# End of a graph in an edge-message kernel: the accumulators' add moves to GpSimd, the normalised write to ScalarE

## The edit

The add of the two accumulators goes from VectorE (L896) to GpSimd, in front of the scaling, and the scaling moves from piece 6 to piece 7 of the next graph. The write of the normalised result goes from VectorE (L908) to ScalarE, as an activation with a scale and a bias; VectorE forms the bias (128x1). The first chunk of a graph accumulates into buffers 2 and 3, and the second chunk goes from them to buffers 0 and 1, for which VectorE waits until GpSimd has added the old ones. GpSimd's loop starts one graph later, with the second graph written out ahead of it.

```diff
                     .then_inc(s_sd, 1)
 
             def finish_deviation(b):
-                act.wait_ge(s_fin, 3 * b + 3)
+                act.wait_ge(s_fin, 2 * b + 2)
                 nc.scalar.activation(fsd[:, 0:1], fmv[:, 1:2], ACT.Sqrt, bias=eps_c[:, 0:1]).then_inc(s_fsd, 1)
+
+            def finish_result(b):
+                act.wait_ge(s_nm, b + 1)
+                nc.scalar.activation(x_all[:, bass.ds(b, 1), :].rearrange("p g n -> p (g n)"), fin[:, 2, :],
+                                     ACT.Identity, bias=fnm[:, 0:1], scale=fsd[:, 1:2]).then_inc(s_res, 1)
...
                     deviation(g, c)
                     if c == 5 and not first:
                         finish_deviation(b - 1)
+                    if c == CHUNKS - 1 and not first:
+                        finish_result(b - 1)
...
-            def scale(b):
-                pool.wait_ge(s_fin, 3 * b + 1)
+            def scale(b, first):
+                pool.wait_ge(s_acc, (b + 1) * P)
+                nc.gpsimd.tensor_tensor(fin[:, 0, :], acc[:, 0, :], acc[:, 1, :], ALU.add).then_inc(s_gam, 1)
+                pool.wait_ge(s_gam, 3 * b + 1)
                 nc.gpsimd.tensor_tensor(fin[:, 1, :], fin[:, 0, :], gammaB[:, :], ALU.mult).then_inc(s_gam, 1)
-                pool.wait_ge(s_gam, 2 * b + 1)
+                if not first:
+                    pool.wait_ge(s_res, b)
+                pool.wait_ge(s_gam, 3 * b + 2)
                 nc.gpsimd.tensor_tensor(fin[:, 2, :], fin[:, 1, :],
                                         x_all[:, bass.ds(b, 1), :].rearrange("p g n -> p (g n)"), ALU.add)\
                     .then_inc(s_gam, 1)
...
-            SCALE_AT = 6
+            SCALE_AT = 7
...
-            with pool.Fori(1, GRAPHS) as b:
+            def graph(b, second):
...
                     if h == SCALE_AT:
-                        scale(b - 1)
+                        scale(b - 1, second)
+
+            graph(1, True)
+            with pool.Fori(2, GRAPHS) as b:
+                graph(b, False)
...
             def finish(b, k):
                 if k == 0:
-                    dve.wait_ge(s_acc, (b + 1) * P)
-                    nc.vector.tensor_tensor(fin[:, 0, :], acc[:, 0, :], acc[:, 1, :], ALU.add).then_inc(s_fin, 1)
+                    dve.wait_ge(s_gam, 3 * b + 3)
+                    nc.vector.bn_stats(fst[:, :], fin[:, 2, :]).then_inc(s_fin, 1)
                 if k == 1:
-                    dve.wait_ge(s_gam, 2 * b + 2)
-                    nc.vector.bn_stats(fst[:, :], fin[:, 2, :]).then_inc(s_fin, 1)
+                    nc.vector.bn_aggr(fmv[:, :], fst[:, :]).then_inc(s_fin, 1)
                 if k == 2:
-                    nc.vector.bn_aggr(fmv[:, :], fst[:, :]).then_inc(s_fin, 1)
-                if k == 3:
                     dve.wait_ge(s_fsd, b + 1)
                     nc.vector.reciprocal(fsd[:, 1:2], fsd[:, 0:1]).then_inc(s_frd, 1)
-                if k == 4:
+                if k == 3:
                     dve.wait_ge(s_frd, b + 1)
-
-                    nc.vector.tensor_scalar(x_all[:, bass.ds(b, 1), :].rearrange("p g n -> p (g n)"), fin[:, 2, :],
-                                            fmv[:, 0:1], fsd[:, 1:2], ALU.subtract, ALU.mult).then_inc(s_res, 1)
-
-            s_frd = sem("finish_inverted")
-            FINISH = {0: 0, 3: 1, 4: 2, 6: 3, 7: 4}
-
-            FINISH_AFTER = 3
+                    nc.vector.scalar_tensor_tensor(out=fnm[:, :], in0=fmv[:, 0:1], scalar=-1.0, in1=fsd[:, 1:2],
+                                                   op0=ALU.mult, op1=ALU.mult).then_inc(s_nm, 1)
+
+            FINISH = {(2, 3): 0, (3, 3): 1, (5, 3): 2, (5, 9): 3}
...
                         else:
-                            if c == 0 and m == 2 and not first:
-                                dve.wait_ge(s_fin, 3 * b - 2)
-                            if c in FINISH and FINISH[c] == 2 and m == FINISH_AFTER and not first:
-                                dve.wait_ge(s_fin, 3 * b - 1)
-
+                            if c == 1 and m == 0 and not first:
+                                dve.wait_ge(s_gam, 3 * b - 2)
+
+                            if FINISH.get((c, m)) == 1 and not first:
+                                dve.wait_ge(s_fin, 2 * b - 1)
                             dve.wait_ge(s_acc, b * P + c * J + m - 1)
-                            a = acc[:, m % 2, :]
-                            before = acc[:, m, :] if c == 0 and m < 4 else a
+                            a = acc[:, m % 2 + (2 if c == 0 else 0), :]
+                            before = acc[:, 2 + m, :] if c == 1 and m < 2 else a
                             nc.vector.scalar_tensor_tensor(out=a, in0=z_of(c, m), scalar=wt[:, slot, m:m + 1],
                                                            in1=before, op0=ALU.mult, op1=ALU.add).then_inc(s_acc, 1)
-                        if c in FINISH and m == (0 if FINISH[c] == 0 else FINISH_AFTER) and not first:
-                            finish(b - 1, FINISH[c])
+                        if (c, m) in FINISH and not first:
+                            finish(b - 1, FINISH[c, m])
```

More of the change, by code:

```diff
@@ L112, in graph_layers_kernel @@
         fsd = sb("fsd", [P, 2])
+        fnm = sb("fnm", [P, 1])
         psum = ctx.enter_context(nc.psum_tensor("psum", [P, 8, 512], F32))
@@ L199, in graph_layers_kernel @@
         s_fin = sem("finish_step")
+        s_frd = sem("finish_inverted")
+        s_nm = sem("finish_shift_ready")
         s_gam = sem("scaled_and_residual_added")
@@ L622, in _ @@
             finish_deviation(GRAPHS - 1)
+            finish_result(GRAPHS - 1)
         @block.gpsimd
@@ L730, in _ @@
                 weigh((GRAPHS - 1) * CHUNKS + c, GRAPHS - 1, c, False)
-            scale(GRAPHS - 1)
+            scale(GRAPHS - 1, False)
         @block.vector
@@ L957, in _ @@
             edge_graph(GRAPHS - 1, False, True)
-            for k in range(5):
-                if k == 2:
-                    dve.wait_ge(s_fin, 3 * GRAPHS - 1)
+            for k in range(4):
+                if k == 1:
+                    dve.wait_ge(s_fin, 2 * GRAPHS - 1)
                 finish(GRAPHS - 1, k)
```

## The program it belongs to

```python
hi = jnp.einsum('bsh,hk->bsk', x, W1[:H])
hj = jnp.einsum('bsh,hk->bsk', x, W1[H:])
h = jax.nn.relu(hi[:, :, None, :] + hj[:, None, :, :] + b1)
y = jnp.einsum('bijk,kl->bijl', h, W2) + b2
y = _layernorm(y, gamma, beta)
out = jnp.einsum('bij,bijh->bih', adj, y)
...
x = _layernorm(x + out, axis=-1)
```

## The kernel as it stood

| what | before |
| --- | --- |
| median of 3 runs | 3125.41 us (3123.96 to 3125.71) |
| the profiled execution | 3125.98 us, its span 3124.2 us |
| busy from 1000 to 2000 us of the span: DVE, ACT, POOL, PE | 953.76, 959.98, 975.54, 847.50 us |
| chain that ended last, by line | DVE L942 23%, PE L432 19%, POOL L691 16%, DVE L896 3% |
| ScalarE, 128x128 ACTIVATE (L580), mean | 298 ns |

### Profiler output for the unedited kernel

How to read it: one execution, slowest core, us unless ns; L and a number is a source line. 1 busy time by engine, 2 the same in 40 slices (tenths; PEclk the granted TensorE clock), 3 DMA queues, 4 the chain that set the end, 5 groups by cost and what they waited for, 6 DMA issues and landing times.

```text
span 3124.2 us, 85052 instructions
## 1 busy us (share of the span) xinstructions
PE 2611.4 (84%) x19651; PEld 2392.1 (77%) x19986; DVE 2892.8 (93%) x10504; ACT 2912.5 (93%) x10915; POOL 2834.4 (91%) x2330
## 2 busy tenths in 40 slices
PE   5887888888888888888888888888888888888887
PEld 4775777777777777777777777777778777777776
DVE  5886799999999999999999999999999999999999
ACT  4987899999999999999999999999999999999998
POOL 2444899999999999999999999999999999999997
PEclk9999899999999999999999999999999999999999
DMA  3220000000000000000000000000000000000000
GB/s 96 85 81 21 1 2 1 2 2 2 2 1 2 2 2 2 1 2 2 2 2 1 2 2 2 2 1 2 2 2 1 2 2 2 2 1 2 2 2 3
DMA packets 53341, 26.41 MB, mean 8 GB/s; under 512 B 2624, under 2 KB 53312, under 8 KB 53312
## 3 DMA queue, kind: packets, MB, share of 16 engines
q1 hardware_dynamic: 53312, 26.09, 3.0%
HBM read 21.89 MB, written 4.19 MB: 8 GB/s over the span
## 4 chain that ended last, share of the span: by engine, by line
DVE 30%; PE 27%; issue 18%; POOL 16%; ACT 5%; DVEq 2%; POOLq 1%; DMA 0%; SPq 0%; ACTq 0%
DVE acc L942 23%; PE psum L432 19%; POOL sq L691 16%; PE psum L429 5%; DVE fin L896 3%; ACT y L462 2%; DVE ss L891 2%; DVEq L939 2%; DVE rs L919 1%; ACT att L499 1%; PE psum L287 1%; POOLq L674 1%; PE psum L374 1%; POOLq L697 0%; POOL hid L674 0%
## 5 line engine op out<-in xcount | busy, mean ns | idle before, releaser
L432 PEld LDWEIGHTS psum<-w2c,hid 128*128 128x128 f32 x16384 | 2161.8, 192 | 55.6
L432 PE MATMUL psum<-w2c,hid 128*128 128x128 f32 x16384 | 2160.8, 275 | 20.5 <-issue 0.4
L942 DVE SCALAR_TENSOR_TENSOR acc<-psum,wt,acc 128x128 f32<-128x128 f32 x8064 | 2147.1, 334 | 0.0
L674 POOL TENSOR_TENSOR hid<-aT_all,bT_all 128x1024 f32 (+1 forms) x1024 | 1943.1, 1898 | 26.5 <-issue 20.6
L567 ACT ACTIVATE hid<-hid 128x1024 f32<-128x1024 f32 x1024 | 1106.7, 1081 | 0.0
L580 ACT ACTIVATE junk<-psum 128x128 f32<-128x128 f32 x4096 | 1063.8, 298 | 0.3 <-PE psum L432 0.3
L429 PE MATMUL psum<-bias,ones 128*128 128x512 bf16 x1727 | 662.4, 384 | 401.9 <-DVE acc L942 399.6
L580 ACT ACTIVATION_READ_ACCUMULATOR junk<-psum 128x1 f32 x4096 | 940.9, 231 | 0.0
L691 POOL TENSOR_TENSOR sq<-sq 128x512 f32<-128x512 f32 x512 | 655.3, 1280 | 3.1 <-ACT sq L575 3.0
L429 PEld LDWEIGHTS psum<-bias,ones 128*128 128x128 bf16 x2048 | 196.9, 96 | 534.9 <-DVE acc L942 515.4
L575 ACT ACTIVATE sq<-psum 128x1024 f32<-128x1024 f32 x512 | 518.7, 1013 | 8.9 <-PE psum L432 2.9
(11 more groups left out here) (112 smaller groups left out, 1095.4 us busy)
## 6 DMA issues: line engine op xcount, KB each, us to landing
xq<-in_x_dram SPq DMA_DIRECT2D x16, 256.0 KB, 2.9
adjq<-in_adj_dram SPq DMA_DIRECT2D x16, 256.0 KB, 2.8
x_all<-in_x_dram SPq DMA_DIRECT2D x16, 256.0 KB, 3.4
adj_all<-in_adj_dram SPq DMA_DIRECT2D x16, 256.0 KB, 3.7
adjr<-in_adj_dram SPq DMA_DIRECT2D x16, 256.0 KB, 2.8
out_dram<-x_all SPq DMA_DIRECT2D x64, 64.0 KB, 1.5
w_sb<-in_L_gnn_W_dram SPq DMA_DIRECT2D x1, 128.0 KB, 2.0
e_w_sb<-in_L_gnn_W_dram SPq DMA_DIRECT2D x1, 128.0 KB, 2.3
```

Source lines behind the costliest of these rows:

```text
L432: last = nc.tensor.matmul(z_of(c, k * BANK + m), hid[:, piece % HR, (k * BANK + m) % PIECE, :], w2c[:, :], start=False, stop=(m == BANK - ...
L674: nc.gpsimd.tensor_tensor(hid[:, h % HR, :, :], aT_all[:, bass.ds(b, 1), :].to_broadcast([P, PIECE, P]), bT_all[:, bass.ds(b, 1), h * PIEC ...
L942: nc.vector.scalar_tensor_tensor(out=a, in0=z_of(c, m), scalar=wt[:, slot, m:m + 1], in1=before, op0=ALU.mult, op1=ALU.add).then_inc(s_acc, 1)
```

## Measured

Run time stayed within half a per cent, up by 0.37%.

The changed kernel takes 3136.15 us (median of 6 runs, 3133.67 to 3139.7), the kernel before in the same comparison 3124.68 us. The ratio is 1.0037, with a 95% interval of 1.0024 to 1.005: slower by about 11.5 us, or 0.18 us for each of the 63 graphs whose end lies within the next graph's chunks.

What follows compares the result with a forecast made beforehand. The prediction took GpSimd to pace the edge stage; +0.65 - 0.35 + 0.05, about +0.33 us for each of 63 graphs, some 20 us, gave 3145 us, 3131 to 3160 with 8 chances in 10.

Steps and rivals of the forecast that it cites:

- GpSimd sets the pace: Edge stage: GpSimd is 97.5% busy, with no idle time in an ordinary chunk of 5.21 us; VectorE mostly works in its shadow.
- VectorE's add of 1.50 us: Chunk with GpSimd's 1.04 us of scaling: stays long without VectorE's add of the accumulators; removal gives back perhaps 0.1 us.
- VectorE's write of 0.79 us: Result write at a graph's end: the weighing after it waited 0.29 us, so removal gives back about 0.3 us per graph.
- The price of GpSimd's add: One 128x128 add and semaphore hand-over added to GpSimd: 0.65 us per graph, from a neighbour's 0.63 us and one more wait.
- A leak of ScalarE's write: ScalarE's added 128x128 ACTIVATE of 0.30 us nearly fits its slack; up to 0.15 us may leak, 0.05 in the sum.
- VectorE's new wait: Second chunk of a graph: VectorE waits for GpSimd's add, in a chunk that GpSimd lengthens anyway; priced at nothing.
- The rival that the chain of waits offered: VectorE's add is on the path (3% of span): about 1.0 us less per graph, 3062 us; faster was given 0.10.

## Review

### Why the prediction was right, and where its sizes were off

**The cause of the outcome.** GpSimd paces the edge stage: it is 97.5% busy there, with no idle time in an ordinary chunk of 5.22 us (from one weighing to the next) and 0.33 us per graph where one turn of its loop ends. So the add of the accumulators, 0.46 us long on GpSimd, went from an engine that could afford it to the one that could not. With the add alone moved, the kernel took 3151.88 us against 3126.07 us; with the write alone moved, 3104.68 us. The change is the sum of a loss of about 0.45 and a gain of about 0.26 us per graph.

**GpSimd sets the pace: right.** An ordinary chunk stayed at 5.22 us on GpSimd although VectorE's busy time fell by 78 us. An independent add put into another of GpSimd's chunks, for which nothing waits, raised the time by 29 us. That is 0.47 us for each of 63 graphs, from an instruction that takes 0.42 us from start to start; the chunk that it was put into grew by 0.39 us.

**VectorE's add of 1.50 us is worth about 0.1 us: right.** The prediction held that it lay beside GpSimd's own scaling in the same chunk. The chunk grew by 0.43 us, when 1039.00 - 1038.46 = 0.54 us of add, from its start to that of the next instruction, came into GpSimd's stream. The difference of 0.11 us is put down to VectorE's add; 0.06 us of it can be read, as the halving of that chunk took 1.28 us on GpSimd from start to start before and 1.22 after. No run took this add off VectorE without giving it to another engine.

**VectorE's write of 0.79 us is worth about 0.3 us: right.** The weighing that it had delayed came 0.26 us earlier once ScalarE did the write, in the changed kernel and with the write alone moved. The prediction put no price on the bias, a product of 128x1 that VectorE got in exchange. It takes 0.68 us, nearly as long as the write. It lies in another chunk, though, where VectorE before the change stood idle about as long in front of its sum of squares:

```profile
1062.19 0.69 DVE L891 TENSOR_REDUCE ss<-sq 128x8 f32<-128x512 f32 x1 [0.67 <-POOL sq L691]
```

On GpSimd that chunk took 5.61 us before and after. So at the end of a graph VectorE is spared little work; what it still does lies where it would have stood idle. Whether the write would have been as cheap in that place on VectorE is open, as no run tried it.

**The price of GpSimd's add: too high.** The step that was off is "0.65 us" for the add and its hand-over, taken from GpSimd's scaling instruction, whose 0.63 us held a hand-over by semaphore of 0.17 us. The new add took 0.54 us from its start to the next instruction's, of which 0.08 us is idle; the hand-over of 0.18 us in front of the residual's add was there before the change too (0.17 us). This term is 0.11 of the 0.18 us per graph by which the predicted terms are too high. (They add up to 0.65 - 0.35 + 0.05 = +0.35 us, some 22 us; the prediction wrote +0.33 and 20 us.)

**A leak of ScalarE's write: there is none.** The prediction added 0.05 us, and the changed kernel's timeline of ScalarE lists no idle time before the write or before its two neighbours:

```profile
1026.70 0.31 ACT L592 ACTIVATE sd<-ss,eps_c 128x16 f32<-128x16 f32 x1
1026.91 0.48 ACT L601 ACTIVATE x_all<-fin,fnm,fsd 128x128 f32 x1
1027.30 1.00 ACT L578 ACTIVATE sq<-psum 128x1024 f32<-128x1024 f32 x1
```

It took 1027.30 - 1026.91 = 0.39 us there. The chunk on GpSimd in which it lies by time took 1027.84 - 1022.60 = 5.24 us, for 5.23 us before the change, and the next one 1033.06 - 1027.84 = 5.22 us. With the terms set right the sum is +0.54 - 0.26 - 0.11 = +0.17 us per graph, 10.7 us, for 11.5 us measured and 20 us predicted.

**VectorE's new wait was priced at nothing: right.** It lasts 0.30 us per graph. A run in which VectorE needs the old accumulators one chunk later, and does not stand there, settles it by its graphs: the 22 of 61 in which TensorE kept its clock took 43.71 us on average, as in the changed kernel. As a whole that run was slower, 3174.56 us, because TensorE's granted clock fell in the other 39.

**The rival that the chain of waits offered: wrong.** The chain put 3% of the span on VectorE's add, and taking 1.50 us and 0.79 us from it, less its usual idle time and the add on GpSimd, would have meant 3062 us. With the add off VectorE and the write left there, the kernel became 0.88% slower. The chain follows one last releaser at each step. In the chunk of the add, from 1031.40 to 1037.02 us of the profile before, it lists VectorE alone, while GpSimd worked through the same stretch with no idle time but the 0.17 us of its own hand-over: a second path of the same length, which the chain does not show.

### What to carry to other kernels

Sum up each engine's stream between two instances of the same instruction, and look for the engine without gaps: an instruction put there costs about its length from start to start, and one taken from elsewhere is worth little more than the idle time that it had caused on that engine. A share in the chain of waits is no price as long as another path of the same length runs beside it. When a change does two things, try each alone: here the better kernel was half of the change, 0.66% faster than before.

### What the runs showed of the hardware that was not expected

**GpSimd's instruction under way sets the length of two of VectorE's.** VectorE's add, 128x128 with both inputs in SBUF, took 1.50 us, and a 128x1 product of two inputs in SBUF takes 0.68 us, longer than the 0.29 us of the statistics over 128x128. They end with GpSimd's instruction, the add 0.15 us behind it and the product 0.02 us, in all graphs in which GpSimd is at work beside them. In the changed kernel (timelines of VectorE and GpSimd):

```profile
1020.01 0.68 DVE L923 SCALAR_TENSOR_TENSOR fnm<-fmv,fsd 128x1 f32<-128x1 f32 x1
```

```profile
1019.40 1.27 POOL L706 TENSOR_TENSOR sq<-sq 128x512 f32<-128x512 f32 x1
```

1020.01 + 0.68 = 1020.69 us, and 1019.40 + 1.27 = 1020.67 us. Before, the add ended at 1075.55 + 1.50 = 1077.05 us, just behind GpSimd's sums (from 1075.00, 1.90 us long), and the write at 1070.71 + 0.79 = 1071.50 us, just behind the sums from 1069.51. Behind the last graph GpSimd stands idle, and there the same add (before) and the same product (after) are short:

```profile
3119.22 0.29 DVE L896 TENSOR_TENSOR fin<-acc 128x128 f32<-128x128 f32 x1
```

```profile
3132.35 0.16 DVE L923 SCALAR_TENSOR_TENSOR fnm<-fmv,fsd 128x1 f32<-128x1 f32 x1
```

The Trainium skill, page "SBUF — State Buffer", section "Who interferes with whom", says that VectorE and GpSimd share a pair of SBUF ports under an exclusive lock, and that a VectorE instruction with two SBUF inputs contends with a GpSimd instruction that reads SBUF. The ends of the add and of the product agree with it. So GpSimd, hardly ever idle, makes such an instruction of VectorE long: alone VectorE needs 0.29 us for the add and not 1.50 us, less than the 0.46 us that the same add takes on GpSimd.

**The same idle time of TensorE cost its clock in some graphs and not in others.** With VectorE's wait moved a chunk later, TensorE stood idle for 2.15 to 2.17 us at one place of each of 61 graphs. In 22 of them the granted clock stayed at 1.00 (2.4 GHz) behind it. In 39 it fell, in the one looked at closely to 0.50 (1.2 GHz) for some 3 us, and these graphs were 1.0 us longer. What separates the two kinds the traces do not show. In the changed kernel the idle time at this place was 1.84 to 1.86 us, and the clock stayed at 1.00 in all 61 graphs. That the longer idle time is what puts the clock at risk is argued from these rows; no run varied it alone.
